# A graph layer's aggregation over edge tiles: visits that meet each node tile's span exactly, and the setup's loads in another order

## The chip, the cores and the metric

The kernel runs on one core of one Trainium2 chip. The engines are TensorE (PE in the rows, its weight loads PEld), VectorE (DVE), ScalarE (ACT), GpSimd (POOL) and SyncE (SP, which here only issues transfers). The metric is the device time in microseconds of one execution.

## The reference, cut to what matters

One layer on a graph with 6250 nodes of 512 features and 100000 edges, sorted by destination. Three parts are added up: an attention over edges (below), a linear attention over all nodes, and then a feed-forward part with eight experts of which each node uses two.

```python
h = x @ W.T
e = leaky_relu(e_src[src] + e_dst[dst])
e = exp(e - segment_max(e, dst)[dst])
alpha = e / segment_sum(e, dst)[dst]
out = segment_sum(alpha[:, None] * h[src], dst)      # the aggregation
```

The destinations are drawn as 6250 u^2 with u uniform, so the first nodes have many more incoming edges than the last.

## The kernel before, in words

Nodes are cut into 49 **node tiles** of 128, edges into 784 **edge tiles** of 128 (`ET`; 782 hold edges). A node tile's edges lie in consecutive edge tiles, and two neighbours usually share the one in which their border falls. The program is a series of stages, each a block of five engine programs that ends with a barrier.

*Setup.* SP loads constants, weights and edge lists, and all of it counts up one semaphore, `loaded`. DVE computes for each node tile its first edge tile and its number of visits (by comparing the last destination of each edge tile with the node tile's border), and for POOL at which count of used rows each slot of the gather's ring is free (`used_by`). A tally of edge tiles goes over PE (`tally_ps`, `before_ps`, `all_ps`), and so does `u_ps`, a product of weights for the next stage. First edge tile and number of visits are packed into one integer (`rout_i`), stored to DRAM (`ranges_d`) and loaded back as one row (`ranges`, one partition), from which engines read registers. Then the next stage (layer norm, `h`) starts: SP's `xb` loads, DVE's `bn_stats`, PE's transposes.

*Aggregation.* POOL gathers the rows of `h` of one edge tile after another (`rows`, 128 x 512 floats, a ring of 16). For an edge tile DVE builds `W` (128 x 128): `is_equal` of the edge's destination with `window` (the node tile's node numbers), times the edge's weight. PE multiplies `W` with the gathered rows and adds into `acc_ps` (each product is two matmul rows in the trace). Edge tiles are taken in **visits** of three (`VT = 3`): DVE builds three `W`, each when PE has used the one before in its slot (`row_used`), then adds all three (128 x 384) to `w_sum`, whose total is needed for the share of the node's own row. A node tile's first visit, the **opening**, is written out; the others stand in a `Fori` loop with a number of trips from a register. Behind the opening stand other things of the node tile: on PE `a_s_ps`, `a_spread_ps`, `a_den_ps`, on DVE `qd`, `den`, `capped`, `a_part`. Behind the loop, PE does `a_l_ps`, `a_y_ps` (8 rows of 512 columns) and `a_T_ps`, DVE the sums of `w_sum` (L1303), `a_mixed`, `a_x`, statistics, and then `window` of the next node tile. The outer loop (`lagged`) holds two node tiles per turn; at its head each engine reads `ranges` (L541, `TENSOR_LOAD`). The number of visits is rounded up, at least two, so that a node tile may take up to two edge tiles that it doesn't need: their `W` is zero.

In the instruction listings below, `REGISTER_ALU` and `ISA` rows are register arithmetic of an engine's sequencer, and a wait is shown in brackets with its semaphore.

## Time and profile before

| | |
|---|---|
| median of three runs | 2663.34 us (2662.54 to 2670.57) |
| profiled execution | 2659.24 us, its span 2657.5 us |
| mean granted TensorE clock | 0.973 |
| busy: PE, DVE, POOL, ACT | 2448.4 (92%), 1613.6 (61%), 1238.8 (47%), 910.5 us (34%) |
| `acc_ps` matmuls (L1166) | 1776 rows, 836.5 us busy |
| gathers (L1058) | 784, 782.3 us busy |
| `W` (L1264) | 888, 298.8 us busy |
| sums over a visit (L1270) | 247, 137.9 us busy |

Shares are of the whole span, over stages with different limits. The two stretches that the change touches are the first 47 us and the aggregation, from 914 to 2104 us; they are read by themselves.

### The profile page before, as it was taken

How to read it: one execution, taken by the hardware profiler on the slowest of the kernel's cores; microseconds unless marked ns; L12 is line 12 of the kernel's file. 1: busy time of each engine (PE TensorE's matmuls, PEld its weight loads, DVE VectorE, ACT ScalarE, POOL GpSimd, SP SyncE). 2: the span in 40 equal slices, each digit the busy share in tenths (PEclk: the TensorE clock that was granted, in tenths of full speed). 3: DMA queues.
4: the chain of work that ended last, by engine and by line, in shares of the span. 5: the costliest groups of instructions: out<-in, count | busy, mean ns of one | idle time of the engine just before them, and what ended most of it. 6: DMA issues, size and time to landing. Idle time of an engine off the chain costs nothing. (4 is left out here: it accounts for less than half of the span.)

```text
span 2657.5 us, 53246 instructions
## 1 busy us (share of the span) xinstructions
PE 2448.4 (92%) x12032; PEld 1387.5 (52%) x12033; DVE 1613.6 (61%) x4099; ACT 910.5 (34%) x1595; POOL 1238.8 (47%) x1258
## 2 busy tenths in 40 slices
PE   3999899999999888999999999999999849999995
PEld 2555566776666422333444444444444437777773
DVE  2555455564322144556666666666666676889986
ACT  0333344442111100001212222333333446777774
POOL 1444530000000277777777665555555214767774
PEclk9999899999999899999999999999999959999998
DMA  4333733331001377777777676666666475777775
GB/s 179 124 129 125 100 113 99 99 99 44 24 24 36 100 205 214 214 213 226 237 244 238 215 219 203 208 203 209 198 191 190 145 265 103 131 127 133 130 131 81
DMA packets 170291, 409.84 MB, mean 154 GB/s; under 512 B 38973, under 2 KB 39005, under 8 KB 169154
## 3 DMA queue, kind: packets, MB, share of 16 engines
q0 software_dynamic: 90512, 280.63, 39.8%
q1 hardware_dynamic: 51298, 76.55, 10.2%
q10 hardware_dynamic: 28368, 51.41, 5.6%
q8 instruction: 40, 0.66, 0.1%
q14 instruction: 73, 0.60, 0.1%
HBM read 339.66 MB, written 68.82 MB: 154 GB/s over the span
## 5 line engine op out<-in xcount | busy, mean ns | idle before, releaser
L1058 POOL DMA_INDIRECT rows<-h_rows,src_col x784 | 782.3, 998 | 477.9 <-PE acc_ps L1166 229.7
L1166 PE MATMUL acc_ps<-rows,W 128*128 x1776 | 836.5, 610 | 56.2 <-DVE W L1264 29.8
L1166 PEld LDWEIGHTS acc_ps<-rows,W 128*128 128x128 f32 x1776 | 310.4, 190 | 522.3 <-issue 521.5
L1264 DVE TENSOR_SCALAR W<-window,dst_col,w_col 128x128 f32<-128x128 f32 x888 | 298.8, 370 | 313.2 <-PE acc_ps L1166 261.2
L1611 POOL DMA_INDIRECT out<-y,token_of x105 | 168.5, 1605 | 115.1 <-issue 46.4
L1097 ACT ACTIVATE a_sd<-a_mv,cst 128x1 f32<-128x1 f32 x49 | 14.4, 295 | 591.8 <-DVE a_mv L1330 591.8
L651 POOL DMA_DIRECT2D alpha_d<-score x1 | 0.6, 573 | 461.6 <-DVE score L969 461.6
L1653 PE MATMUL o_ps<-w,hidT 128*128 x420 | 202.8, 605 | 8.5 <-DVE z L1713 2.7
L1643 PE MATMUL hid_ps<-xsT,w_now 128*128 128x128 f32 x1680 | 206.6, 277 | 0.2 <-issue 0.2
L1643 PEld LDWEIGHTS hid_ps<-xsT,w_now 128*128 128x128 f32 x1680 | 197.6, 193 | 1.0 <-issue 1.0
L775 PEld LDWEIGHTS q_ps<-hxnT,wqkv 128*128 128x128 f32 x1568 | 182.5, 193 | 12.0 <-issue 12.0
L775 PE MATMUL q_ps<-hxnT,wqkv 128*128 128x128 f32 x1568 | 186.6, 278 | 0.0
L502 PE MATMUL h_ps<-wg,hxnT 128*128 128x512 f32 x392 | 182.9, 610 | 0.0
L783 PE MATMUL n_ps<-kb,fold_w 128*128 128x512 f32 x392 | 179.9, 602 | 0.0
L1205 PE MATMUL a_y_ps<-fold_w,qd 128*128 128x512 f32 x392 | 179.9, 602 | 0.0
L768 PE MATMUL k_ps<-wqkv,hxnT 128*128 128x512 f32 x392 | 178.4, 598 | 0.0
L1616 POOL DMA_INDIRECT xs<-xf_rows,token_of x105 | 132.9, 1266 | 93.6 <-DVEq L1700 49.7
L1270 DVE TENSOR_TENSOR w_sum<-w_sum,W 128x384 f32<-128x384 f32 x247 | 137.9, 558 | 36.5 <-DVE W L1264 4.3
L875 DVE TENSOR_TENSOR k_sum<-k_sum,kb 128x512 f32<-128x512 f32 x49 | 33.7, 687 | 190.4 <-ACT kb L685 172.5
L768 PEld LDWEIGHTS k_ps<-wqkv,hxnT 128*128 128x128 f32 x392 | 74.5, 192 | 92.2 <-issue 92.2
L846 DVE TENSOR_TENSOR prod<-mask,row_ps 128x392 f32<-128x392 f32 x98 | 54.6, 558 | 110.8 <-PE row_ps L723 107.3
L685 ACT ACTIVATE kb<-k_ps 128x512 f32<-128x512 f32 x49 | 29.2, 597 | 256.0 <-PE k_ps L768 256.0
(301 smaller groups left out, 3430.7 us busy)
## 6 DMA issues: line engine op xcount, KB each, us to landing
lo_row<-src_lo SPq DMA_DIRECT2D x98, 256.0 KB, 3.3
xb<-in_x SPq DMA_DIRECT2D x49, 256.0 KB, 2.7
h_rows<-kb SPq DMA_DIRECT2D x49, 256.0 KB
fold_w<-in_x SPq DMA_DIRECT2D x49, 256.0 KB
rows<-h_rows,src_col POOLq DMA_INDIRECT x784, 3.7
a_own<-h_rows ACTq DMA_DIRECT2D x49, 256.0 KB, 3.8
a_xr<-in_x ACTq DMA_DIRECT2D x49, 256.0 KB, 5.2
out<-a_x ACTq DMA_DIRECT2D x49, 256.0 KB, 4.6
```

The lines of the kernel that those rows point to most:

```text
L502: last = nc.tensor.matmul(h_ps[s % 2][:], hT[s % 2][:, c, :], wg[:, c, :], start=(c == 0), stop=(c == KC - 1))
L768: last = nc.tensor.matmul(k_ps[:], hT[s][:, c, :], wqkv[:, c, D:2 * D], start=(c == 0), stop=(c == KC - 1))
L775: last = nc.tensor.matmul(q_ps[:, j * P:(j + 1) * P], wqkv[:, c, j * P:(j + 1) * P], hT[s][:, c, :], start=(c == 0), stop=(c == KC - 1))
L783: last = nc.tensor.matmul(n_ps[c][:], normed[s][:, c * P:(c + 1) * P], kb[s][:], start=False, stop=False, skip_group_check=True)
L1058: nc.gpsimd.indirect_dma_start(G[:, n % ROWS, :], None, h_rows, bass.IndirectOffsetOnAxis(ap=src_col[:, n:n + 1], axis=0)).then_inc(row_in ...
L1166: nc.tensor.matmul(acc_ps[s][:], W[:, j, :], G[:, ds(row, 1), :].rearrange("p o d -> p (o d)"), start=(opens and j == 0), stop=(j == VT - ...
L1205: last = nc.tensor.matmul(y_ps[:], qd[s][:, c, :], fold_w[:, c, :], start=(c == 0), stop=(c == KC - 1))
L1264: nc.vector.tensor_scalar(W[:, j, :], window[:], dst_col[:, ds(at_tile + j, 1)], w_col[:, ds(at_tile + j, 1)], ALU.is_equal, ALU.mult).the ...
L1270: nc.vector.tensor_tensor(w_sum[:], w_sum[:], W[:], ALU.add).then_inc(summed, 1)
L1611: nc.gpsimd.indirect_dma_start(out, bass.IndirectOffsetOnAxis(ap=token_of[:, t:t + 1], axis=0), y[s][:], None, compute_op=ALU.add).then_in ...
L1643: last = nc.tensor.matmul(hid_ps[s][:, f * P:(f + 1) * P], w1_now[s][:, c, f * P:(f + 1) * P], rowsT[s][:, c, :], start=(c == 0), stop=(c ...
L1653: last = nc.tensor.matmul(o_ps[s][:], hidT[s][:, f, :], w2[:, ds(e, 1), f, :].rearrange("p o d -> p (o d)"), start=(f == 0), stop=(f == FC ...
```

## The change

*Number and width of visits.* A node tile takes as many edge tiles as it spans, at least nine: an opening of two, then `threes` visits of three, then `twos` (one to three) visits of two. `ranges` packs first edge tile, threes and twos; what was counted in visits is now counted in edge tiles. `W` has five slots: the opening uses slots 1 and 2, visits of three 0 to 2, visits of two 3 and 4. A visit of two waits for `row_used` such that only the edge tile right before may be unused. There are two `Fori` loops per node tile instead of one. The opening clears the third part of `w_sum` and copies two. `window` of the next node tile is built right behind the loops.

*Setup.* The loads are split over four semaphores and ordered anew; DVE starts when two are there. PE does the tally before `u_ps`. The store of `ranges` moves to SP's fourth load of the next stage and the load to its sixth; `temp`, `src_col` and `wqkv` are waited for at that stage's end. DVE's arithmetic for the ranges has five more small dependent steps.

```diff
-AT_BITS = 10
+AT_BITS, FULL_BITS = 10, 9
+LEAST = 3 * VT
+OPEN, THREE, TWO = (1, 2), (0, 1, 2), (3, 4)
...
-            for dst, src in ((cst[:], a["consts"]), (wg[:], a["wg"]), (w_nat[:], a["w_nat"]),
-                             (wqkv[:], a["wqkv"]), (avec[:], a["avec"]), ...
-                sp.dma_start(dst, src).then_inc(loaded, 16)
+            for dst, src in ((last_i, a["last_col"]), (cst[:], a["consts"])):
+                sp.dma_start(dst, src).then_inc(first_in, 16)
+            for dst, src in ((lin_i[:], a["src_lin"]), (src_row[:], a["src_row"]), (dst_i[:], a["dst_col"]),
+                             (dst_row[:], a["dst_row"]), (last_bc[:], a["dst_last"].partition_broadcast(NT))):
+                sp.dma_start(dst, src).then_inc(loaded, 16)
+            sp.dma_start(avec[:], a["avec"]).then_inc(u_in, 16)
+            sp.dma_start(w_nat[:], a["w_nat"]).then_inc(u_in, 16)
+            sp.dma_start(wg[:], a["wg"]).then_inc(wg_in, 16)
             sp.wait_ge(nothing_ready, 1)
             sp.dma_start(starts_d[0:EP, :]..., nothing).then_inc(zero_out, 16)
+            for dst, src in ((temp[:], a["temp"]), (src_col[:], a["src_col"]), (wqkv[:], a["wqkv"])):
+                sp.dma_start(dst, src).then_inc(wqkv_in, 16)
             sp.wait_ge(ints, 2)
             sp.dma_start(src_lo.rearrange("(p c) -> p c", p=LC), lin_lo[:]).then_inc(saved, 16)
-            sp.wait_ge(ints, 18)
-            sp.dma_start(ranges_d, rout_i[:, 0:2]).then_inc(saved, 16)
-            sp.wait_ge(saved, 32)
-            sp.dma_start(ranges[:], ...).then_inc(r_loaded, 16)
-            sp.wait_ge(r_loaded, 16)
+            sp.wait_ge(saved, 16)
             sp.wait_ge(zero_out, 16)
...  # DVE, aggregation
-        def visit(v, at_tile, opens):
-            for j in range(VT):
+        def place(t):
+            nc.vector.tensor_scalar(window[:], C["iota_row"], C["tile_start"][:, ds(t, 1)], None, ALU.add).then_inc(window_ready, 1)
+
+        def visit(u, at_tile, slots, used, opens=False):
+            n = len(slots)
+            for j, slot in enumerate(slots):
                 if j == 0:
-                    hold(dve, summed, v + 1)
-                dve.wait_ge(row_used, VT * v + j + 1)
-                nc.vector.tensor_scalar(W[:, j, :], window[:], ...
+                    hold(dve, summed, u + 1)
+                dve.wait_ge(row_used, u + (j + used))
+                nc.vector.tensor_scalar(W[:, slot, :], window[:], ...
-            hold(dve, w_ready, VT * v + VT)
+            hold(dve, w_ready, u + n)
             if opens:
-                nc.vector.tensor_copy(w_sum[:], W[:]).then_inc(summed, 1)
+                nc.vector.memset(w_sum[:, 2, :], 0.0)
+                nc.vector.tensor_copy(w_sum[:, 0:2, :], W[:, slots[0]:slots[0] + n, :]).then_inc(summed, n)
             else:
-                nc.vector.tensor_tensor(w_sum[:], w_sum[:], W[:], ALU.add).then_inc(summed, 1)
+                nc.vector.tensor_tensor(w_sum[:, 0:n, :], w_sum[:, 0:n, :], W[:, slots[0]:slots[0] + n, :], ALU.add).then_inc(summed, n)
...
-                tile_at = tile_of(dve, first, start)
-                with dve.Fori(start + 1, stop) as v:
-                    visit(v, tile_at(v), False)
-                hold(dve, summed, stop + 1)
+                with dve.Fori(0, threes) as k:
+                    done = dve.snap(k * VT + 2)
+                    visit(dve.snap(at + done), tile_behind(dve, first, done, 3), THREE, 1)
+                with dve.Fori(0, twos) as k:
+                    done = dve.snap(threes * VT + k * 2 + 2)
+                    visit(dve.snap(at + done), tile_behind(dve, first, done, 2), TWO, 2)
+                if not isinstance(t, int) or t < NT - 1:
+                    place(t + 1)
+                hold(dve, summed, dve.snap(at + threes * VT + twos * 2 + 3))
                 nc.vector.tensor_tensor(w_sum[:, 0, :], w_sum[:, 0, :], w_sum[:, 1, :], ALU.add).then_inc(half_summed, 1)
```

PE's `visit` and loops change in the same way.

On SP, the setup's transfers in order before:

```order
L280 DMA cst<-in_consts 128x1967
L280 DMA wg<-in_wg 128x2048
L280 DMA qT<-in_w_nat 128x2048
L280 DMA wqkv<-in_wqkv 128x6144
L280 DMA qT<-in_avec 128x8
L280 DMA temp<-in_temp 128x4
L280 DMA src_col<-in_src_col 128x784
L280 DMA qT<-in_dst_col 128x784
L280 DMA qT<-in_src_lin 98x1024
L280 DMA qT<-in_src_row 128x784
L280 DMA dst_row<-in_dst_row 128x786
L280 DMA qT<-in_last_col 112x7
```

and now (before, `in_dst_last`, `starts_d`, `src_lo`, `ranges_d` and `ranges` follow; now `src_col`, `wqkv` and `src_lo` do):

```order
L278 DMA qT<-in_last_col 112x7
L278 DMA cst<-in_consts 128x1967
L281 DMA qT<-in_src_lin 98x1024
L281 DMA qT<-in_src_row 128x784
L281 DMA qT<-in_dst_col 128x784
L281 DMA dst_row<-in_dst_row 128x786
L281 DMA qT<-in_dst_last 49x784
L282 DMA qT<-in_avec 128x8
L283 DMA qT<-in_w_nat 128x2048
L284 DMA wg<-in_wg 128x2048
L286 DMA starts_d<-qT 128x1568
L288 DMA temp<-in_temp 128x4
```

The small lists stand first, the 3 MB of `wqkv` last.

On DVE, the end of the loop and what follows, before (the rows from the sum over a visit to the first sum behind the loop):

```order
L1270 TENSOR_TENSOR w_sum<-w_sum,W 128x384 [waits a_w_ready]
L1300 ISA
L1300 REGISTER_ALU
L1300 COMPARE_AND_BRANCH
L195 ISA
L195 REGISTER_ALU x2
L1303 TENSOR_TENSOR w_sum<-w_sum 128x128 [waits a_summed]
```

and now, from the sum of a visit of two:

```order
L1295 TENSOR_TENSOR w_sum<-w_sum,W 128x256 [waits a_w_ready]
L1327 ISA
L1327 REGISTER_ALU
L1327 COMPARE_AND_BRANCH
L1279 ISA
L1279 TENSOR_SCALAR window<-cst 128x128
L197 REGISTER_ALU x2
L197 ISA
L197 REGISTER_ALU
L197 ISA
L1333 TENSOR_TENSOR w_sum<-w_sum 128x128 [waits a_summed]
```

`window` and five register rows stand in front of the first sum. At the head of a visit in the loop, before:

```order
L1263 ISA [waits a_summed]
L1264 ISA [waits a_row_used]
L1264 REGISTER_ALU
L1264 ISA
L1264 TENSOR_SCALAR W<-window,dst_col,w_col 128x128
```

and now, in the loop of visits of two:

```order
L1327 ISA
L197 REGISTER_ALU
L197 ISA
L1287 REGISTER_ALU [waits a_summed]
L1288 REGISTER_ALU [waits a_row_used]
L1288 REGISTER_ALU
L1288 ISA
L1288 TENSOR_SCALAR W<-window,dst_col,w_col 128x128
```

Two register rows more stand ahead of the wait for `a_summed`, behind it as many as before; the loop of visits of three has one fewer behind it.

## Rows read from the trace of the kernel before

**Rows 1.** Timeline, setup, all engines: start us, us, engine line op out<-in [idle before<-releaser]

```profile
0.76 0.40 SPq L280 DMA_DIRECT2D cst<-in_consts  x1
...
14.82 0.35 SPq L282 DMA_DIRECT2D starts_d<-qT  x1
25.04 0.17 DVE L324 TENSOR_SCALAR qT<-qT 112x7 int32<-112x7 int32 x1 [24.90 <-DMA qT<-in_dst_last]
...
25.07 6.99 PE L303 MATMUL u_ps<-qT 128*128 128x2 f32 x32 [25.07 <-DMA qT<-in_dst_last]
...
35.16 0.21 DVE L340 COPY qT<-tally_ps 128x49 f32<-128x49 f32 x1 [5.82 <-PE tally_ps L308]
...
43.07 0.55 DVE L388 SCALAR_TENSOR_TENSOR used_by<-use_ps,cst 1x384 int32<-1x384 f32 x1 [1.32 <-PE use_ps L317]
...
47.37 0.83 SPq L425 DMA_DIRECT2D xb<-in_x  x2
```

**Rows 2.** Windows of the setup: busy us (instructions) of each engine, granted clock, DMA share, GB/s

```profile
5.00:10.00 5.00, 0.00 (x0) 0.00 (x0) 0.00 (x0) 0.00 (x0) 0.00 (x0) 1.00 1.04 437
20.00:25.00 5.00, 0.00 (x0) 0.00 (x0) 0.00 (x0) 0.00 (x0) 0.00 (x0) 1.00 1.03 329
30.00:35.00 5.00, 5.00 (x24) 4.95 (x24) 0.00 (x0) 0.00 (x0) 0.00 (x0) 1.00 0.01 2
```

**Rows 3.** Windows, same columns, late in the aggregation

```profile
1800.00:1900.00 100.00, 96.17 (x328) 48.46 (x327) 68.24 (x181) 32.73 (x51) 53.67 (x53) 1.00 0.64 198
```

**Rows 4.** Timeline of POOL, early in the aggregation

```profile
1101.75 0.95 POOL L1058 DMA_INDIRECT rows<-h_rows,src_col  x1 [0.30 <-issue]
```

**Rows 5.** Timeline of PE, node tiles 34, 35 and the opening of 36

```profile
1862.91 2.84 PE L1166 MATMUL acc_ps<-rows,W 128*128 x6 [1.50 <-DVE W L1264]
1865.59 0.28 PE L1158 MATMUL a_s_ps<-cst,w_total 128*128 128x1 f32 x2
...
1867.42 8.25 PE L1166 MATMUL acc_ps<-rows,W 128*128 x18
1875.50 0.95 PE L1198 MATMUL a_l_ps<-router,a_xfT 128*128 128x8 f32 x8
...
1880.26 2.74 PE L1166 MATMUL acc_ps<-rows,W 128*128 x6
...
1884.67 8.12 PE L1166 MATMUL acc_ps<-rows,W 128*128 x18
1892.62 0.95 PE L1198 MATMUL a_l_ps<-router,a_xfT 128*128 128x8 f32 x8
...
1898.53 1.55 PE L1166 MATMUL acc_ps<-rows,W 128*128 x3 [0.98 <-DVE W L1264]
```

**Rows 6.** Timeline of DVE, node tile 34 and the opening of 35

```profile
1862.33 0.86 DVE L1264 TENSOR_SCALAR W<-window,dst_col,w_col 128x128 f32<-128x128 f32 x3 [0.71 <-DVE window L1281]
...
1866.29 0.93 DVE L1264 TENSOR_SCALAR W<-window,dst_col,w_col 128x128 f32<-128x128 f32 x3
...
1870.92 0.56 DVE L1270 TENSOR_TENSOR w_sum<-w_sum,W 128x384 f32<-128x384 f32 x1
1872.00 0.65 DVE L1264 TENSOR_SCALAR W<-window,dst_col,w_col 128x128 f32<-128x128 f32 x2 [0.53 <-PE acc_ps L1166]
1873.00 0.35 DVE L1264 TENSOR_SCALAR W<-window,dst_col,w_col 128x128 f32<-128x128 f32 x1 [0.35 <-PE acc_ps L1166]
1873.49 0.56 DVE L1270 TENSOR_TENSOR w_sum<-w_sum,W 128x384 f32<-128x384 f32 x1
1874.28 0.29 DVE L1303 TENSOR_TENSOR w_sum<-w_sum 128x128 f32<-128x128 f32 x1 [0.23 <-DVE w_sum L1270]
...
1879.28 0.86 DVE L1264 TENSOR_SCALAR W<-window,dst_col,w_col 128x128 f32<-128x128 f32 x3 [0.57 <-DVE window L1281]
```

**Rows 7.** The loop's line on PE's sequencer: duration ns min/median/max, first and last start us

```profile
L1191 PEldq COMPARE_BRANCH  x247: 73/213/229, 921.2 to 2103.1; - x124
```

**Rows 8.** DMA issues of the setup: line queue op, count, KB, us to landing

```profile
starts_d<-qT SPq DMA_DIRECT2D x1, 784.0 KB, 12.1
```

More of the change, by code:

```diff
@@ L298, in _ @@
                     def _(pe):
-                        pe.wait_ge(loaded, 208)
-                        for k in range(KC):
-                            for j in range(KC):
-                                last = nc.tensor.matmul(u_ps[:, 2 * k:2 * k + 2], w_nat[:, j, k * P:(k + 1) * P],
-                                                        avec[:, j, :], start=(j == 0), stop=(j == KC - 1))
-                        last.then_inc(u_done, 1)
                         pe.wait_ge(tallied, 4)
@@ L559, in node_ranges, with tile_behind @@
                 return of
-            def tile_of(eng, first, start):
-                offset = eng.snap(first - start * VT)
-                return lambda v: nc.s_assert_within(eng.snap((v * VT + offset) & ((1 << AT_BITS) - 1)), 0, ET - VT,
-                                                    skip_runtime_bounds_check_because="a node tile's visits end at most two edge tiles behind the last that is full")
+            def tile_behind(eng, first, n, width):
+                return nc.s_assert_within(eng.snap((first + n) & ((1 << AT_BITS) - 1)), 0, ET - width,
+                                          skip_runtime_bounds_check_because="a node tile's visits end with the edge tile of its last edge")
             normed = [fold_w[:, s, :] for s in (0, 1)]
@@ L1176, in _ @@
                             t, s, i = now
-                            first, start, stop = range_of(t)
+                            first, at, threes, twos = range_of(t)
                             pe.wait_ge(mixed_ready, t + 1)
-                            visit(start, first, s, True)
+                            visit(at, first, s, OPEN, True)
                         if back:
@@ L1189, in _ @@
                                 denominators(t + 4)
-                            tile_at = tile_of(pe, first, start)
-                            with pe.Fori(start + 1, stop) as v:
-                                visit(v, tile_at(v), s, False)
+                            with pe.Fori(0, threes) as k:
+                                done = pe.snap(k * VT + 2)
+                                visit(pe.snap(at + done), tile_behind(pe, first, done, 3), s, THREE)
+                            with pe.Fori(0, twos) as k:
+                                done = pe.snap(threes * VT + k * 2 + 2)
+                                visit(pe.snap(at + done), tile_behind(pe, first, done, 2), s, TWO)
                         if back5:
@@ L1279, in _ @@
                             t, s, i = now
-                            first, start, stop = range_of(t)
-                            nc.vector.tensor_scalar(window[:], C["iota_row"], C["tile_start"][:, ds(t, 1)], None, ALU.add).then_inc(window_ready, 1)
+                            first, at, threes, twos = range_of(t)
                             hold(dve, window_ready, t + 1)
-                            visit(start, first, True)
+                            visit(at, first, OPEN, 1, True)
                             scaled_q(t, s)
```

88 lines of the change are left out of this document (53 added, 35 removed).

## The prediction

> **What bounds the kernel now.** Two stretches matter: the setup, and the aggregation from 914 to 2104 us. I read the setup first, as a list of instructions in order of time. SP issues its thirteen loads from 0.76 us on, and the VectorE (DVE) chain begins at 25.04 us, when the last has landed, though its first instruction needs only a table of 3 KB [rows 1]. Then hardly a byte moves, and the chain runs on alone: at 35.16 it has idled 5.82 us for TensorE (PE), which was busy with `u_ps` first; at 43.07 it computes its last result; then `ranges` goes out to DRAM and back, and the first load of the next stage is issued at 47.37 [rows 1]. While loads run, the queues move 437 GB/s (329 with the smaller rows at the end), DMA busy all the time; from 30 us on it is idle [rows 2]. So 47.4 us go to 25 us of loading and then 22 us of a serial chain, one after the other.
>
> In the aggregation I read busy time by windows: from 1800 to 1900 us PE is at 96 of 100 us, at a granted clock of 1.00, the 2.4 GHz level [rows 3]. POOL issues one gather per 1.25 us (0.95 and 0.30 idle) [rows 4]. A node tile with n edge tiles must wait n x 1.25 us for its gathers and needs n x 0.88 us on PE plus some 7 us of other matmuls (below); 1.25 n = 0.88 n + 7 gives n = 19. The large node tiles at the front (114, 47, 37, 30, 27, 26 edge tiles, numbers 0 to 5, counted from the sorted destinations of the inputs) wait for gathers; from about number 6 on (23 edge tiles and fewer) the gathers are ahead, and the pair PE and DVE sets the pace. Only there can a saved edge tile pay.
>
> Which of the two ends last? I read node tiles 34 and 35 on PE and on DVE side by side. PE opens node tile 34 at 1862.91, comes to the looped visits at 1867.42, ends them at 1875.50 and opens the next at 1880.26 [rows 5]. The three looped visits take 8.08 us, 2.69 each; the three of node tile 35 take 7.95, 2.65 each. The opening's three edge tiles take 2.68 (to 1865.59), 0.89 each with the start in it; I use 0.87 to 0.88. Three edge tiles at PE's own speed are then 2.6, so in the loop DVE costs PE only some 0.05 a visit. But the opening of node tile 36, at 1898.53, comes 5.91 us after the visits instead of 4.76, and 0.98 us of that is a wait for DVE's `W` [rows 5]. DVE's chain behind the last looped visit: last `W` starts 1873.00, the sum over the visit at 1873.49, then 5.79 us of statistics up to the next opening's first `W` at 1879.28 [rows 6], which PE can use 0.58 later (1862.33 to 1862.91) [rows 5, 6]. That is 1879.86 against PE's 1880.26: DVE is only 0.4 us behind PE in the better node tiles, and late in every second one, where the loop turns and DVE reads registers. **DVE has no room: what is taken from PE alone, PE will mostly spend waiting.**
>
> **The change in the aggregation.** Counted from the inputs, node tiles 6 to 48 use 603 edge tiles before (201 visits of three) and 550 after: 43 openings of two, 102 visits of three, 79 of two. Per node tile:
>
> *Opening.* PE has one edge tile less: 4.51 - 0.88 = 3.63 us from the opening to the first looped visit. On DVE the first looped `W` starts 3.96 after the opening's first (1862.33 to 1866.29) [rows 6]; one `W` less (0.26: three take 0.86, one 0.35) and a narrower copy, a memset added, a register row less, make 3.5, and PE may start 0.58 after a `W` as before, so PE sets it: 3.65. Gain 0.86.
>
> *Visits of three.* DVE has one register row less per turn; the 0.05 goes. 2.62 instead of 2.65: some 2 us over all 102.
>
> *Visits of two.* PE needs 1.75. DVE: from a visit's sum to the next `W` 1.08 now (1870.92 to 1872.00), of which the sum itself is 0.56 [rows 6] and the rest four register rows and two waits, so 0.1 a row. After: the sum on 256 columns is priced between the 0.56 for 384 and the 0.29 for 128 [rows 6], 0.42; it frees nothing, as the register rows run beside it and there are two more: 1.2. From second `W` to sum 0.49. The second `W` of a visit of two must wait for the previous visit's last matmul, about 0.3 after this visit's first matmul starts. So the next visit's first matmul is at 0.3 + 0.49 + 1.2 + 0.58 = 2.6 us for the first pair; the third visit comes after 2.1, as then both `W` are built in a row. A visit of two costs 2.1 to 2.6, not 1.75.
>
> *Tail.* The window is now built in front of the waits instead of behind them. That takes some 0.55 off the front of the next node tile (window, its semaphore, a register row) and puts 0.35 into the tail (five register rows): 5.79 becomes 5.6. From the first matmul of the last visit to the next opening: 0.3 + 0.49 + 5.6 + 0.58 = 7.0 with one visit of two (PE alone would take 1.75 + 4.76 = 6.5); 6.5 for the second of two, whose `W` is early; 6.85 for a third. Before it is 2.6 + 4.76 = 7.4.
>
> Sum against before, 4.51 + 2.65 (b - 1) + 4.76 for b visits:
> one visit of two (10, 13, 16 edge tiles ...; same number of visits): 3.65 + 7.0 - 4.51 - 2.65 - 4.76 = **-1.2 us**;
> two of them (9, 12, 15; same edge tiles but for the padding, one visit more): 3.65 + 2.6 + 6.5 - 11.92 = **+0.9**;
> three (11, 14, 17; one edge tile less, one visit more): 3.65 + 2.6 + 2.1 + 6.85 - 14.57 = **+0.7**.
> In the odd node tiles DVE's tail is longer before and after alike; I take the same differences. Node tiles 6 to 48 have 20, 10 and 13 of these: -24 + 9 + 9 = -6, less 2 for the visits of three, and +4 for the last four node tiles, which all have nine edge tiles and where PE already waits for DVE, so that the opening gains half. Node tiles 0 to 5 wait for gathers and give 0 to -1. **Aggregation: -4 us.** The ends: if PE got all it no longer does, -53 x 0.88 = -47; if a visit of two cost what one of three does and the opening gained nothing, +2.65 in 23 node tiles, +61. Why -4: the DVE rows name each link, and only the register rows are priced by analogy.
>
> A page's figure beside this: the Trainium skill (Advanced Engine Details and Errata, Control Flow Timing) gives a compare-and-branch 108 ns. The trace has 213 ns in the median for PE's own loop turn here [rows 7], so page and row differ and the row is used. With the page's figure PE's register rows would be off the path of a third visit of two, about 0.1 us in 13 node tiles.
>
> **The change in the setup.** The loads that the chain needs come first: the last column and the constants (1 MB by their shape), then five with 1.7 MB. At 0.437 MB per us for the first and 0.329 for the others [rows 2] these are 2.3 and 5.2 us; with 2 to 3 us from issue to the first landing and 1 for the many tiny rows of the last column (both estimates) DVE starts at about 6 to 7 and has the others at 12. PE does the tally before `u`, so the idle 5.82 goes, and the copy of 35.16 comes at 13. From it the chain takes 8.5 us [rows 1], one more for five small steps: 22.5, or 25 as PE's `u_ps` (6.99 us, 25.07 [rows 1]) now runs ahead of the chain's last two matmuls. But SP's queue still has 9.6 MB, and `src_lo` is stored behind all of it. The trace shows that this queue keeps order: `starts_d`, issued at 14.82 behind the loads, landed 12.1 us later, at 26.9 [rows 1, 8]. With the same bytes in another order and `src_lo` (0.2 MB, 0.7 us) last, I put the end at 27.6, and allow 0.7 from there to the next stage's first load: 28.3 for 47.37, **-19 us**. Bounds: -22 (end with DVE, 25) and -12 (chain as slow as before from 13 us on, with `u` in front). The store and load of `ranges` move into the next stage, at its fourth and sixth loads of SP's queue, where each costs SP an issue (the 0.35 and 0.40 of [rows 1] are such); the load waits for the store, and h_rows stores and x loads are queued behind it, but the store was issued some 8 us earlier. Nothing. `temp`, `src_col`, `wqkv` are waited for at that stage's end.
>
> The rule that speaks against this edit: the Trainium skill (DMA: Bandwidth & Descriptors, Queues, rings and completion order) says that descriptors are consumed in ring order and that a semaphore write lands behind all earlier writes of its engine. By that rule, the trace agrees, and it is why the end is put at 27.6 and not at DVE's 22.5 to 25.
>
> **Sum.** -19 - 4 = -23. The profiled execution took 2659.2 us (2657.5 of it span), the median of three runs is 2663.3; against the median: **2640 us**.
>
> **Rivals.** (1) *Every edge tile taken away pays* (chance 0.20): DVE catches up because narrower sums and one `W` less shorten it too. For it: DVE idles for PE between the looped `W`. Against: PE's wait at the opening of 1898.53 [rows 5]. -47 - 19: 2597; part of the way more likely than all. (2) *DVE's lockstep costs more than I count* (0.16). Only two slots serve the visits of two, and each needs the row before freed. This is the rival of the other sign: with 2.65 for each visit of two and nothing from the opening it is +61 - 19, 2705. It decides from +27 us in the aggregation, that is 0.4 us more in each of 79 visits of two than in my sum; that would be slower by over 0.3%, chance 0.04. Against it: W, sum and turn each have a row. (3) *The setup gives less* (0.06): the end stays with the serial chain; -12 - 4, 2647. (4) Mine (0.58): aggregation between -14 and +9, 2630 to 2653.
>
> **Numbers.** 0.3% is 8 us, about what a measurement of this kernel can tell from no change. Faster needs an aggregation under +11: 0.85; same between +11 and +27: 0.11; slower 0.04. The range leaves out a tenth on each side: aggregation -30 to +14: 2614 to 2656.
>
> **What would show it.** DVE's first instruction at 6 to 7 us; first `xb` load at 28 to 29 instead of 47.4. In the aggregation: 3.65 from opening to first looped visit, 2.6 then 2.1 between visits of two, a wait of PE for `W` at nearly every opening, node tiles of 10 edge tiles shorter by about 1, of 9 and 12 longer by about 1; PE's busy share down by some 45 us while the stretch hardly shrinks. Wrong would be a stretch shorter by 20 us or more (DVE had room that I did not see) or longer by 10 (lockstep).

## The result and the profile after

The changed kernel takes 2652.5 us in the median of 10 runs (2642.7 to 2660.5), the kernel before 2663.8 (10 runs, 2661.8 to 2670.6): ratio 0.9954, 95% interval 0.9937 to 0.9970, some 12 us less where 23 were predicted. Its profiled execution took 2650.2 us, the span 2648.4. The time lies inside the range. Nearly all of the difference to 2640 lies in one stretch, the aggregation, which was forecast 4 us shorter and came out 8 us longer.

The profile page of the changed kernel, engines, then the groups of the aggregation's matmuls and of `W` (columns: count | busy us, mean ns | idle before, and what ended it):

```profile
PE 2424.0 (92%) x11918; PEld 1362.3 (51%) x11919; DVE 1603.0 (61%) x4123; ACT 911.3 (34%) x1595; POOL 1231.5 (47%) x1258
...
L1182 PE MATMUL acc_ps<-rows,W 128*128 x1662 | 807.2, 616 | 89.7 <-DVE W L1288 57.8
...
L1288 DVE TENSOR_SCALAR W<-window,dst_col,w_col 128x128 f32<-128x128 f32 x831 | 287.0, 366 | 355.0 <-PE acc_ps L1182 265.6
```

The same row of the kernel before:

```profile
L1166 PE MATMUL acc_ps<-rows,W 128*128 x1776 | 836.5, 610 | 56.2 <-DVE W L1264 29.8
```

PE is busy 24.4 us less, yet the span is only 9.1 us shorter, though the aggregation began 18.8 us earlier. The 114 `acc_ps` rows fewer gave back waiting: the idle time ahead of them that ends with DVE's `W` is 57.8 us, where it was 29.8.

*Setup.* The timeline of the changed kernel, setup, answers to [rows 1]:

```profile
6.70 0.17 DVE L325 TENSOR_SCALAR qT<-qT 112x7 int32<-112x7 int32 x1 [6.56 <-DMA cst<-in_consts]
...
12.48 0.69 DVE L335 TENSOR_SCALAR qT<-qT 98x1024 int32<-98x1024 int32 x1 [3.78 <-DMA qT<-in_dst_last]
...
14.77 0.20 DVE L342 COPY qT<-tally_ps 128x49 f32<-128x49 f32 x1
...
24.53 0.55 DVE L396 SCALAR_TENSOR_TENSOR used_by<-use_ps,cst 1x384 int32<-1x384 f32 x1 [0.99 <-PE use_ps L318]
...
28.69 1.29 SPq L433 DMA_DIRECT2D xb<-in_x  x3
```

DVE starts at 6.70 in place of 25.04, has the other lists at 12.48, ends at 25.1, and the first `xb` load goes out at 28.69, not 47.37. The 3.6 us between DVE's end and that load are the queue's: the last thing that SP waits for, for 8.9 us and until 28.1, is the landing of `src_lo`.

*Aggregation.* From its first to its last `acc_ps` matmul it is 1196.3 us long, 1188.2 before: 8.1 longer, -4 predicted. PE's timeline, node tiles 34 (11 edge tiles), 35 (10) and the opening of 36, answers to [rows 5]:

```profile
1846.88 1.98 PE L1182 MATMUL acc_ps<-rows,W 128*128 x4 [1.87 <-DVE W L1288]
...
1850.74 4.86 PE L1182 MATMUL acc_ps<-rows,W 128*128 x10
1856.13 4.08 PE L1182 MATMUL acc_ps<-rows,W 128*128 x8 [0.53 <-SPq L1060]
1860.06 0.95 PE L1217 MATMUL a_l_ps<-router,a_xfT 128*128 128x8 f32 x8
...
1864.38 0.60 PE L1231 MATMUL a_T_ps<-cst,a_xf 128*128 128x128 f32 x4
1864.83 1.98 PE L1182 MATMUL acc_ps<-rows,W 128*128 x4
...
1868.51 5.41 PE L1182 MATMUL acc_ps<-rows,W 128*128 x12
1874.18 1.98 PE L1182 MATMUL acc_ps<-rows,W 128*128 x4 [0.26 <-DVE W L1288]
...
1882.55 1.98 PE L1182 MATMUL acc_ps<-rows,W 128*128 x4 [1.63 <-DVE W L1288]
```

Node tile 34 takes 17.95 us from opening to opening; before it took 17.35 with twelve edge tiles [rows 5]. Node tile 35 takes 17.72, before 18.27. Two matmul rows of an edge tile follow each other at 0.429 us, so an edge tile is 0.858 and three are 2.57. The 0.53 ahead of 1856.13 is put down to SP in the row, but it too is a wait for `W`, which PE can use 0.58 after its start at 1855.55 below. The same stretch on DVE:

```profile
1850.13 0.94 DVE L1288 TENSOR_SCALAR W<-window,dst_col,w_col 128x128 f32<-128x128 f32 x3
1851.22 0.56 DVE L1295 TENSOR_TENSOR w_sum<-w_sum,W 128x384 f32<-128x384 f32 x1 [0.15 <-DVE W L1288]
1853.04 0.35 DVE L1288 TENSOR_SCALAR W<-window,dst_col,w_col 128x128 f32<-128x128 f32 x1 [1.26 <-PE acc_ps L1182]
1853.75 0.35 DVE L1288 TENSOR_SCALAR W<-window,dst_col,w_col 128x128 f32<-128x128 f32 x1 [0.36 <-PE acc_ps L1182]
1854.24 0.43 DVE L1295 TENSOR_TENSOR w_sum<-w_sum,W 128x256 f32<-128x256 f32 x1
1855.55 0.67 DVE L1288 TENSOR_SCALAR W<-window,dst_col,w_col 128x128 f32<-128x128 f32 x2 [0.88 <-PE acc_ps L1182]
```

The `W` at 1853.04 is the first of a visit of two, 1.82 us behind the sum's start. The trace of DVE's sequencer has register rows for 0.9 of it (out of one loop, into the next), then 0.66 of waiting until PE ended a matmul at 1852.72, then the visit's own rows. The slot that it writes was last read by the node tile before. The second visit of two has its `W` at 1855.55, 1.31 after the start of the sum before it, and the sequencer's trace has register rows for all of that.

### The profile page after: what moved, and what is told of

Same layout as the page of the kernel before. It is cut to its first block and busy times, and to the rows that moved or that the text cites. A ratio compares the mean times of both kernels' runs of the same rounds, so it can differ in the third digit from the quotient of the medians.

```text
span 2648.4 us, 53439 instructions
## 1 busy us (share of the span) xinstructions
PE 2424.0 (92%) x11918; PEld 1362.3 (51%) x11919; DVE 1603.0 (61%) x4123; ACT 911.3 (34%) x1595; POOL 1231.5 (47%) x1258
## 5 line engine op out<-in xcount | busy, mean ns | idle before, releaser
L1074 POOL DMA_INDIRECT rows<-h_rows,src_col x784 | 771.9, 985 | 491.1 <-PE acc_ps L1182 244.2
L1182 PE MATMUL acc_ps<-rows,W 128*128 x1662 | 807.2, 616 | 89.7 <-DVE W L1288 57.8
L1182 PEld LDWEIGHTS acc_ps<-rows,W 128*128 128x128 f32 x1662 | 285.1, 189 | 552.7 <-issue 548.3
L1288 DVE TENSOR_SCALAR W<-window,dst_col,w_col 128x128 f32<-128x128 f32 x831 | 287.0, 366 | 355.0 <-PE acc_ps L1182 265.6
L1295 DVE TENSOR_TENSOR w_sum<-w_sum,W 128x384 f32<-128x384 f32 (+1 forms) x275 | 141.4, 514 | 40.6 <-DVE W L1288 4.9
```

The lines of the kernel that those rows point to most:

```text
L1074: nc.gpsimd.indirect_dma_start(G[:, n % ROWS, :], None, h_rows, bass.IndirectOffsetOnAxis(ap=src_col[:, n:n + 1], axis=0)).then_inc(row_in ...
L1182: nc.tensor.matmul(acc_ps[s][:], W[:, slot, :], G[:, ds(row, 1), :].rearrange("p o d -> p (o d)"), start=(opens and j == 0), stop=(j == le ...
L1288: nc.vector.tensor_scalar(W[:, slot, :], window[:], dst_col[:, ds(at_tile + j, 1)], w_col[:, ds(at_tile + j, 1)], ALU.is_equal, ALU.mult). ...
```

## The experiments

Twelve kernels were run. Each stands against the runs of the kernel before made beside it (medians 2660.5 to 2661.5; 2663.8 for the changed one), and where two of these kernels are compared below, it is by their differences to it, each of which is known to 2 to 4 us. Lengths of the aggregation are those of the profiled executions, from the first to the last `acc_ps` matmul.

| kernel | median us | to before | ratio, 95% interval |
|---|---|---|---|
| changed | 2652.5 | -11.3 | 0.9954 (0.9937 to 0.9970) |
| setup only | 2642.4 | -19.0 | 0.9928 (0.9915 to 0.9941) |
| visits only | 2670.8 | +9.3 | 1.0034 (1.0025 to 1.0044) |
| setup and window | 2632.0 | -29.5 | 0.9898 (0.9884 to 0.9912) |
| changed, relaxed wait | 2631.8 | -29.7 | 0.9893 (0.9878 to 0.9907) |
| changed, 8 fillers | 2659.9 | -1.6 | 0.9996 (0.9987 to 1.0005) |
| changed, 4 fillers | 2651.1 | -10.3 | 0.9967 (0.9955 to 0.9979) |
| before without sums | 2659.4 | -1.0 | 0.9998 (0.9988 to 1.0008) |
| changed without sums | 2657.8 | -2.6 | 0.9985 (0.9975 to 0.9996) |
| relaxed without sums | 2637.7 | -23.7 | 0.9914 (0.9900 to 0.9928) |
| opening of two, threes | 2619.9 | -40.6 | 0.9852 (0.9837 to 0.9867) |
| opening of four, threes | 2614.4 | -46.0 | 0.9828 (0.9815 to 0.9842) |
| the same, tail later | 2582.2 | -79.2 | 0.9705 (0.9692 to 0.9717) |

### Setup only, visits only

The kernel before with the changed setup and loads; and the changed visits with the setup of before.

```diff
 # setup only: as in the change, and in the aggregation nothing
-   for dst, src in ((cst[:], a["consts"]), (wg[:], a["wg"]), (w_nat[:], a["w_nat"]), ...
+   for dst, src in ((last_i, a["last_col"]), (cst[:], a["consts"])):
+       sp.dma_start(dst, src).then_inc(first_in, 16)
```

> The kernel before with the change's setup alone: the loads in order of need, VectorE starting on two of them, the ranges written and read back during the norm stage. The visits stay three edge tiles each. If the setup's gain is its own, the first load of x comes some 19 us earlier and so does everything behind it: 18 to 19 us less than the kernel before, about 2645 us, and below the changed kernel (2652). If the gain is partly given back later by itself (a gather or a ring that starts earlier only to wait), it is under 14 us, about 2650 or more.

> The other half alone: the setup and loads of the kernel before, with the opening of two, the visits of three and of two, and the window built ahead. The prediction's sum gave this part -4 us (2659). What the two traces show since (the aggregation 8 us longer, the first visit of two 2.88 us behind the last visit of three where 2.62 was taken) makes it 5 to 10 us slower than the kernel before, about 2671. Rival: the part is worth what was predicted and the rest was lost because the aggregation starts earlier, beside other transfers and in another clock state; then it is 0 to 4 us faster than the kernel before.

Measured: -19.0 and +9.3. They add up to -9.7, near the -11.3 of both together, so, within what these differences are known to, the two parts don't disturb each other, and an earlier start of the gathers loses nothing. The setup's step of the sum was right to a microsecond; the other part is slower than before, not 4 us faster. The rival expectation of the visits-only kernel, that the part itself was worth what was predicted, falls.

### Setup and window

```diff
 # on top of setup only
+                            if not isinstance(t, int) or t < NT - 1:
+                                place(t + 1)
                             hold(dve, summed, stop + 1)
```

> The setup-only kernel with one part more of the change: the window of the next node tile built behind the last visit, no longer ahead of its opening. Visits of three edge tiles and the rounding stay as in the kernel before. It moves 0.29 us of VectorE and its register row out of the stretch between the last step of a node tile and the next opening. If VectorE ends last there, 43 openings gain 0.1 to 0.4 us: 4 to 17 us under the setup-only kernel (2642), about 2632. If TensorE ends last at most openings, 0 to 3 us.

Measured: 10.5 us under setup only, in the middle of the first theory's range. PE's timeline of this kernel, three openings:

```profile
1801.90 2.84 PE L1174 MATMUL acc_ps<-rows,W 128*128 x6 [0.70 <-DVE W L1276]
...
1818.58 0.60 PE L1220 MATMUL a_T_ps<-cst,a_xf 128*128 128x128 f32 x4
1819.02 2.74 PE L1174 MATMUL acc_ps<-rows,W 128*128 x6
...
1837.52 2.84 PE L1174 MATMUL acc_ps<-rows,W 128*128 x6 [1.32 <-DVE W L1276]
```

The openings at 1801.90 and 1837.52 wait for `W`; they end the odd node tiles, where the outer loop turns and DVE reads `ranges`. The opening at 1819.02 follows the transposes at once, on PE's own time. So the window can pay only where the outer loop turns, and so it does: the aggregation is 8.0 us shorter than with the setup only (1181.5 to 1189.5), 6.7 of it in the odd ones of node tiles 6 to 47, none in the even ones. (The two profiled executions differ by 12.2, 4.3 of it ahead of the aggregation, where the kernels are the same.) With that, the change's parts are: setup -19.0, window -10.5, and visits of two and three with an opening of two the rest to -11.3, **+18**. The visits-only kernel says the same: +9.3 is -10.5 and +19.8. By the traces the third part is +14.8 in the aggregation (1196.3 to 1181.5).

### Relaxed wait

The first visit of two of a node tile no longer waits for the second and third matmul of the last visit of three, whose slots it doesn't use. This costs three register rows more per visit of two.

```diff
-    visit(dve.snap(at + done), tile_behind(dve, first, done, 2), TWO, 2)
+    visit(dve.snap(at + done), tile_behind(dve, first, done, 2), TWO, dve.snap((k + 1) & 2))
```

> The changed kernel, but the first visit of two of a node tile no longer waits for the matmuls of the last visit of three: its two slots were last read by the visit of two of the node tile before. The wait's target needs two more register rows for each visit of two, about 0.1 us each on VectorE by the traces. If the 2.88 us step is that wait, it becomes 2.6 or less at 43 places while the 79 visits of two pay 0 to 0.2 us: between 11 us faster and 5 us slower than the changed kernel, most likely -3 (2649). If the step is VectorE's own registers at a loop's end and start, it stays at 2.9 or grows, and the time rises by 5 to 15 us.

Measured: 18 us under the changed kernel, more than either theory gave. Its aggregation is 1180.5 us, 15.8 shorter. PE, the same node tile 34, then DVE:

```profile
1834.19 1.98 PE L1182 MATMUL acc_ps<-rows,W 128*128 x4 [1.26 <-DVE W L1288]
...
1837.95 4.55 PE L1182 MATMUL acc_ps<-rows,W 128*128 x10
1842.76 1.98 PE L1182 MATMUL acc_ps<-rows,W 128*128 x4 [0.25 <-DVE W L1288]
1845.20 1.98 PE L1182 MATMUL acc_ps<-rows,W 128*128 x4 [0.47 <-DVE W L1288]
...
1851.35 0.60 PE L1231 MATMUL a_T_ps<-cst,a_xf 128*128 128x128 f32 x4
```

```profile
1839.93 0.63 DVE L1288 TENSOR_SCALAR W<-window,dst_col,w_col 128x128 f32<-128x128 f32 x2 [0.85 <-PE acc_ps L1182]
1840.71 0.43 DVE L1295 TENSOR_TENSOR w_sum<-w_sum,W 128x256 f32<-128x256 f32 x1
1842.17 0.35 DVE L1288 TENSOR_SCALAR W<-window,dst_col,w_col 128x128 f32<-128x128 f32 x1 [1.03 <-PE acc_ps L1182]
...
1844.61 0.63 DVE L1288 TENSOR_SCALAR W<-window,dst_col,w_col 128x128 f32<-128x128 f32 x2 [1.02 <-PE acc_ps L1182]
```

The five edge tiles from 1837.95 run through in 4.55 us where they took 4.86, and both `W` of the first visit of two are built in a row. But from 1839.93 to 1844.61 DVE goes from the first visit of two to the third in 4.68, 2.34 each, while two edge tiles are 1.72 on PE. So in this node tile, with one visit of three, the wait was a cost, and DVE's rows for a visit are another. Behind a single visit of three (12 node tiles) the step to the first visit of two goes from 2.88 to 2.68 us. Behind two or more (30 node tiles) it goes from 2.86 to 2.93, since with the wait gone the register rows of the change of loops still stand there; there my first theory falls.

Over node tiles 6 to 44 those with one visit of two gain 0.34 us on average, with two 0.43, with three 0.40. In the visits themselves only those with two gain it. With one and with three the gain comes at the node tile's end: the two `W` of the last visit are now built 0.29 us apart instead of 0.7, so that DVE's sum starts 0.1 to 0.2 us behind that visit's first matmul instead of 0.6, and DVE's chain to the next opening starts that much sooner. At the odd ends, where PE waits for that chain, the opening comes 0.4 us earlier in these two classes. At the even ends PE opens on its own time (6.58 us from the last visit instead of 6.68 and 6.64), and since DVE's first `W` now stands 0.92 us ahead of it instead of 0.61, DVE no longer delays the first looped visit of the odd node tiles: 3.55 us from the opening instead of 3.66.

In the even node tiles the first looped visit comes 3.74 us behind the opening instead of 3.86, and this the wait doesn't explain. At the opening both kernels have the same instructions in the same order; DVE's register row behind the opening's first `W` starts 0.02 us after it in this one and 0.13 in the other. Why isn't shown: the two kernels differ in register rows elsewhere. That is 0.11 x 21, 2.3 us of the 15.8, and a comparison of any two kernels here may hold something of that kind.

### Fillers

Transposes of the identity into the bank that the opening then overwrites keep PE busy ahead of it: eight, then four.

```diff
                             pe.wait_ge(mixed_ready, t + 1)
+                            for _ in range(FILL):
+                                nc.tensor.transpose(acc_ps[s][:, 0:P], C["ident"], C["ident"])
                             visit(at, first, s, OPEN, True)
```

> The changed kernel with eight transposes of the identity in front of each opening, into the bank that the opening then overwrites; they fill TensorE's idle time there, on values nobody reads. If the halved clock at two places of the aggregation (3.4 us each, each costing about 1.5 us) and the runs' spread with their mean clock are what holds the changed kernel back, the aggregation stays at the full clock and the time falls by 3 to 8 us (2644 to 2649), with a narrower spread. If the clock there matters little, the time is unchanged within 2 us, or rises where a transpose delays an opening (49 x 0.1 to 0.3 us, up to +12).

> The changed kernel with four transposes of the identity ahead of each opening where the other filler kernel had eight: that one kept the full clock through the whole aggregation and yet lost, since each opening of an even node tile came 0.88 us later (4.83 us behind the fold's first matmul, 3.95 before); four transposes less are 1.1 us less. So the openings should come when they did, and what is left is the clock: if the two to seven halved stretches of 3.4 us seen in kernels with these visits cost about 1.5 us each, 3 to 8 us less than the changed kernel and a narrower spread, about 2646; if the clock costs nothing, no difference (2650 to 2652).

Measured: 8 fillers +9.7 against the changed kernel, 4 fillers +1.0. The changed kernel's granted clock fell to half in two stretches of 3.4 us in the aggregation; the windows around the first:

```profile
1395.00:1405.00 10.00, 7.98 (x27) 3.78 (x25) 5.75 (x16) 1.05 (x3) 6.98 (x7) 1.00 0.75 218
1405.00:1410.00 5.00, 4.94 (x17) 2.85 (x18) 4.16 (x12) 3.58 (x5) 0.91 (x1) 0.66 0.34 104
1410.00:1420.00 10.00, 9.84 (x27) 4.13 (x24) 4.34 (x11) 1.46 (x2) 4.97 (x7) 1.00 0.63 188
```

The opening of node tile 12 falls in it and takes 5.33 us to the first looped visit, like the one of node tile 14, where the others take 3.86: 1.5 us each, 3 in all. With eight fillers there was no such stretch, and the kernel still lost. PE's timeline with four of them tells why:

```profile
1843.68 3.68 PE L1227 MATMUL a_y_ps<-fold_w,qd 128*128 128x512 f32 x8
1847.20 0.60 PE L1234 MATMUL a_T_ps<-cst,a_xf 128*128 128x128 f32 x4
1847.63 0.60 PE L1197 MATMUL acc_ps<-cst 128*128 128x128 f32 x4
1849.72 1.98 PE L1183 MATMUL acc_ps<-rows,W 128*128 x4 [1.48 <-DVE W L1291]
```

This is an odd node tile's end, where the fillers lie in the idle time. The end of node tile 34, an even one:

```profile
1863.66 3.68 PE L1227 MATMUL a_y_ps<-fold_w,qd 128*128 128x512 f32 x8
...
1867.62 0.60 PE L1197 MATMUL acc_ps<-cst 128*128 128x128 f32 x4
1868.05 1.88 PE L1183 MATMUL acc_ps<-rows,W 128*128 x4
```

At the even ones the opening now comes 4.39 us after the first `a_y_ps` matmul (4.83 with eight) instead of 4.03 on average: eight `a_y_ps` rows and four transposes are 3.95 by themselves, so there is no idle time there to fill. 21 x 0.36 is 8 us lost; the aggregation is 2.5 us longer (1198.8), so some 5 us came back, and with one halved stretch in place of two at most 1.5 of them by the clock. My expectation that four would delay nothing read the 0.88 as a remainder when it was the fillers' whole price, 8 x 0.11. That the clock holds the changed kernel back by more than 3 us in the profiled run isn't supported. Between its runs time and clock go together: the lowest run, 2642.7, had a mean granted clock of 0.974, the highest, 2660.5, 0.968. Which of the two is the cause isn't shown.

### Without the running sum

These three kernels leave out the sum over a visit in the loops, so that their row sums are wrong; a bare semaphore row stands in its place.

```diff
-    nc.vector.tensor_tensor(w_sum[:, 0:n, :], w_sum[:, 0:n, :], W[:, slots[0]:slots[0] + n, :], ALU.add).then_inc(summed, n)
+    dve.sem_inc(summed, n)
```

> The kernel before without the running sum in its looped visits (row sums wrong), for comparison. If the three matmuls bound a visit, 158 looped visits gain 0 to 0.1 us each, and with a little at the ends the kernel gains 0 to 20 us. If VectorE sets the pace, 158 x 0.56 = 88 us are gained.

> The changed kernel, which leaves out VectorE's running sum of W in the looped visits (the row sums are then wrong; the wait it stands for is counted up by a bare semaphore instruction). If a visit of three is bound by its three matmuls (3 x 0.858 = 2.57 us against 2.58 to 2.67 seen) and only the visits of two and the steps between loops by VectorE, the 102 visits of three gain 0 to 0.1 us each, and the 79 visits of two 0.3 to 0.7 us each: 25 to 55 us faster than the changed kernel, 2600 to 2625. If VectorE sets every visit's pace, as the prediction took it, each of the 181 visits (and those of tiles 0 to 5 not at all) gains its add and the step to the next W, 0.56 and 0.43 us: 80 us or more, under 2575.

> The relaxed kernel (first visit of two free of the wait for the last visit of three) that also leaves out VectorE's running sum in the looped visits, so that its row sums are wrong. With the wait gone, VectorE's own work for a visit of two (2.23 us from one to the next) stands against two matmuls of 1.72 us, so the sum's 0.43 us and its step should count now at the first visit of two, and at the others as far as the wait on their two slots allows: 43 x 0.2 to 0.5 us and a little at the ends, 8 to 25 us under the relaxed kernel's 2632. If it gains nothing as in the changed kernel, the slots' waits bound the other visits of two entirely.

Measured: -1.0 for the kernel before, which is nothing; the changed kernel without sums is 9 us slower than with them by the differences (-2.6 for -11.3) and 5 by the medians, the relaxed one 6 slower (-23.7 for -29.7). None gains. So the idea that VectorE's arithmetic sets the pace of a visit falls in all three. DVE, changed kernel without sums, the same place in node tile 34:

```profile
1865.45 0.34 DVE L1288 TENSOR_SCALAR W<-window,dst_col,w_col 128x128 f32<-128x128 f32 x1 [1.97 <-PE acc_ps L1182]
1866.16 0.34 DVE L1288 TENSOR_SCALAR W<-window,dst_col,w_col 128x128 f32<-128x128 f32 x1 [0.36 <-PE acc_ps L1182]
1868.01 0.61 DVE L1288 TENSOR_SCALAR W<-window,dst_col,w_col 128x128 f32<-128x128 f32 x2 [1.51 <-PE acc_ps L1182]
```

From the second `W` to the next visit's first, 1.85 us, 1.80 with the sum: the register rows of the turn take the same time whether a sum runs beside them or not. The relaxed kernel's expectation (8 to 25 us gained) took the 0.43 of the sum as part of that chain and was wrong. In the profiled runs most of the loss is clock: the aggregation is 10.6 us longer (1206.9), and it had seven half-clock stretches where the changed kernel's had two, at 1.5 us each. That run was the slowest of its ten, so for the median this isn't shown.

### Visits of three alone, behind an opening of two or four

The setup rounds a node tile's span up to the opening and a whole number of visits of three; the loop of visits of two is gone.

```diff
-OPEN, THREE, TWO = (1, 2), (0, 1, 2), (3, 4)
+NO = 4
+OPEN, THREE = (3, 0, 1, 2), (0, 1, 2)
...
-                            with dve.Fori(0, twos) as k: ...
```

> As the opening of four, with an opening of two: visits of three alone behind it, 875 edge tiles, 167 looped visits in node tiles 6 to 48. Against the setup-only kernel 9 looped visits more (+24) and 43 openings of one edge tile less (-0.86 each, -37): about 2630 (2622 to 2642). If edge tiles alone count it equals the opening of four; by turns it is the slower of the two by 0 to 10 us.

> The changed kernel's setup, but an opening of four edge tiles (a fourth W slot) and then visits of three alone, rounded up: 874 edge tiles in the whole, 138 looped visits in node tiles 6 to 48 where the kernel before has 158 and the changed one 181 (102 of three, 79 of two). If what costs is the number of turns of the loops and the steps between visits, and a visit of three is bound by its three matmuls (2.58 us), then against the setup-only kernel (2642) 20 visits of 2.6 us go (-52) and 43 openings get one more edge tile (0.7 to 1.0 us each, +30 to +43): 2620 to 2633, faster than the relaxed kernel or equal to it. If the edge tiles themselves are what costs, 874 against 831 at 0.86 us are +37 us against the changed kernel, 2685.

Measured: 2619.9 and 2614.4. The opening of four has 43 edge tiles more than the changed kernel (874 to 831) and is 35 us faster: the edge tiles that the change took away cost more than they gave. What cost it is above all the visits of two with their loop. The opening of two has 875 edge tiles and, in node tiles 6 to 48, 167 looped visits where the changed kernel has 181, and is 29 us faster; from it to the opening of four 29 looped visits go and only 5 us more. Against the kernel with setup and window (888 edge tiles, visits of three as well) the two have 13 and 14 edge tiles fewer, 11 and 12 us by PE's 0.858, and are 11 and 17 us faster: that fits an edge tile that pays in full where no visit of two comes in. These kernels change opening, turns and edge tiles together, so that no one of these has its own price. The opening of four lies under the range given by 6 us, the opening of two by 2; the sums started from the setup-only kernel and left out the window's 10.5 us.

### The tail behind the next opening

```diff
 # DVE, opening of four: x2, its statistics, reciprocal and shift move from the node tile's end ...
-                        if back2: ...  x2, bn_stats, bn_aggr
-                        if back3: ...  reciprocal, nm
 # ... to behind the next opening, ahead of a_part
+                        if back3: ...
+                        if back4: ...
```

> The opening of four, with the block that ends a node tile on VectorE (x2, its statistics, the reciprocal and the shift, 3.6 us) moved from ahead of the next opening to behind it. In the opening-of-four kernel TensorE's rows run on without a gap over whole node tiles and its idle time ahead of the aggregation's matmuls is 26 us in 840. If TensorE is the bound there, moving VectorE's block gives 0 to 10 us (2604 to 2614); it costs 5 to 40 us if the first visit of three then waits for VectorE in place of the opening. If VectorE's end of a node tile still were the bound, 43 x 1 us or more would go (under 2570).

Measured: 2582.2, 32 us under the opening of four, where 0 to 10 were expected. Windows of 100 us of both (busy us of PE, PEld, DVE, ACT, POOL; clock, DMA share, GB/s), the opening of four first:

```profile
1760.00:1860.00 100.00, 97.87 (x342) 50.04 (x341) 66.95 (x185) 33.41 (x51) 60.37 (x58) 1.00 0.66 208
```

```profile
1700.00:1800.00 100.00, 100.00 (x348) 51.30 (x346) 70.75 (x194) 35.98 (x54) 57.09 (x59) 1.00 0.66 211
```

PE goes from 97.87 to 100.00 busy. Its idle time ahead of `acc_ps` rows that ends with DVE's `W`, over the whole stage, goes from 24.2 us to 0.9: that is 23 of the 32. 23.2 of the 24.2 stood at 20 openings, all behind odd node tiles, and none is left there. The expectation had this idle time before it (26 us) and took a stretch without gaps, an even node tile, for the rule. Now a node tile of 13 edge tiles takes PE's own time:

```profile
1738.22 3.60 PE L1177 MATMUL acc_ps<-rows,W 128*128 x8
...
1743.49 7.99 PE L1177 MATMUL acc_ps<-rows,W 128*128 x18
...
1756.08 3.60 PE L1177 MATMUL acc_ps<-rows,W 128*128 x8
```

17.86 us: 13 x 0.858 is 11.15, and the other matmuls are 6.7. By that measure node tile 34 with twelve edge tiles would be 17.0 in the kernel before, and took 17.35; with eleven it would be 16.15 in the changed one, and took 17.95. The change took 0.86 us off PE there and put 1.45 of waiting in.

## Why the prediction was right, and where its size was off

*As a whole.* The setup's -19 was right, and it outweighs the rest, so that the time fell inside the range. The aggregation's -4 had the wrong sign: it is +8.1. Its steps were off by more than that, 22 us to the slow side in node tiles 6 to 47, and some of it was luck: about 8 us of rounding and allowance in the sum (-1.27, 0.83 and 0.63 us were rounded to -1.2, 0.9 and 0.7, and +4 put in for the last four node tiles) and 3.4 us in node tiles 0 to 5 went the other way. The range's upper end, too, is 2 us under its own sum (2663 - 19 + 14 is 2658).

*Setup, -19.* Right in each step: start 6.70 (6 to 7), the other loads 12.48 (12), DVE's end 25.1 (22.5 to 25), first `xb` load 28.69 (28.3), -19.0 by the setup-only kernel. Only the copy predicted at 13 came at 14.77, without effect. That the queue's order and not DVE sets the end fits the trace: DVE had ended 3.0 us before `src_lo` landed. (The 9.6 MB said to be left in the queue are more than all its transfers, 9.4 MB by their shapes; the sum doesn't use them.)

*Node tiles 0 to 5, 0 to -1.* They gave -3.4 in the trace.

*Opening, 3.65.* **This is the first of two steps that failed.** It is 3.98 on average in even node tiles and 3.63 in odd ones (medians 3.86 and 3.66), where the kernel before has 4.46 and 4.35 and not 4.51 throughout: a gain of 0.48 and 0.72 for the 0.86 of the sum, 11 us less over 42 node tiles, 3 of them the two halved stretches. The sum let DVE come to its first looped `W` 3.5 us behind the opening's first and so took PE for the bound. DVE takes 3.82 and 3.66 (3.96 and 3.91 before), and PE's first looped row follows that `W` by 0.59 in the median, as closely as it ever does: DVE sets this step.

*Visits of three, 2.62.* 2.65 on average (59 steps in node tiles 6 to 47), 2.58 at best, which is PE's 3 x 0.858. It was 2.65 before too, so the register row less gave nothing.

*From the last visit of three to the first visit of two.* **This is the other step that failed**: the sum had no term for it and took it as a visit of three, 2.62. It is 2.87 on average over 42 node tiles, 0.25 x 42 or 10.5 us. The change from one loop to the next has DVE register rows (0.9 us) that PE's three matmuls don't cover, and behind a single visit of three the first `W` also waits for a matmul whose slot it doesn't use. The relaxed kernel took the wait away: 2.68 behind a single visit of three, 2.93 elsewhere. How much of that kernel's 18 us is the wait stays open; of the 15.8 in the aggregation 2.3 aren't.

*Visits of two, 2.6 then 2.1.* 2.53 and 2.08 on average: right. Their reason, register rows beside which the sum runs free, is borne out by the kernels without sums. For visits of three the words "DVE has no room" were too strong: they are PE's own but for 0.08 us, in either kernel.

*Classes.* One visit of two: -0.79 (predicted -1.2, 20 node tiles: 8 us); three: +0.98 (+0.7, 13 node tiles: 4 us); two: +1.35 in six, +1.2 to +1.9 in the last four, 15 us where 9 and 4 were predicted. Even and odd node tiles don't have "the same differences": -0.98 and -0.67 in the first class.

*Tail.* At even node tiles 6.66 us from the last visit's first matmul to the next opening (7.42 before), close to PE's own 6.58; at odd ones 8.43 (8.76 before). So PE waits for `W` at 21 of the openings of node tiles 7 to 48, twenty of them behind odd ones, and not "at nearly every opening". At the even ends DVE's chain from its last sum to the next `W` went from 5.8 to 5.5 us, as the sum has it, but PE ends last there; at the odd ends it didn't move (7.3 and 7.4). The window's move was sized at 0.2 us in each of 43 node tiles, 9 us; the window kernel shows 10.5, but by its trace 0.3 in every second one. The size is right, its place isn't.

*PE's busy share* was to fall by some 45 us and fell by 24.4. A row that the next one doesn't follow at once counts with 0.59 us and not with 0.43, and the halved stretches count as busy.

*Rivals.* That every edge tile taken away pays is refuted for this change, though the kernels with visits of three alone fit it. The lockstep rival had the sign of this part right (+18 for the visits without the window), but not the size from which the kernel is slower, and not the place: the visits of two themselves took what the sum gave them.

## What to carry to other kernels

Where two engines hand a buffer back and forth, count what the slower of them pays per turn of a loop, its register rows included, and not only per item: 43 more items in fewer and wider turns were 35 us faster here. A second loop behind the first costs its own entry, and a wait written for the steady turn also holds at the first. And when a mean idle time is small, look for it in every second turn before calling an engine full: here 24 us sat in the node tiles where the outer loop turns, and moving 3.6 us of work behind the opening gave 32. Last, a total inside the range doesn't prove the sum: compare it term by term, since here two terms missed by 11 us each and others hid half of it.

## What was not expected of the hardware

Taking 0.43 to 0.56 us of vector work out of each looped visit changed nothing in the kernel before (2659.4 to 2660.5 us) and gained nothing in the changed one, which was 5 to 9 us slower. In the changed kernel's DVE trace a `TENSOR_LOAD` of `ranges` takes 0.97 us behind node tile 35 (0.52 to 1.67 over the aggregation), and 2.3 us pass there from a node tile's last result (1879.67) to the next opening's `W` (1881.97) where the outer loop turns, 0.4 us where it doesn't. The granted clock fell to half for single stretches of 3.4 us in the aggregation of some profiled runs, at 1.5 us each where it could be read: seven times in the changed kernel without sums, six with the visits alone, three in the relaxed one without sums, two in the changed, the relaxed and the one before without sums, one with four fillers, and never in the other seven, the kernel before among them. And in the even node tiles DVE came to its first looped `W` 0.1 us later or earlier with code elsewhere (3.84 us behind the opening's first in the changed kernel, 3.74 in the relaxed one), which nothing here explains.
